# A decoder layer on one core: batch 0's q is copied to the heads by selection matmuls, its row maxima reach the scores head by head, and the bias and context jobs move

### What does this kernel compute?

```python
# 1. self-attention, 8 query heads of 16, one k and one v for all heads
q = einsum('btc,qcd->bqtd', x, Wq); k = x @ Wk; v = x @ Wv
wei = softmax(where(causal, einsum('bqtd,bsd->bqts', q, k) * C**-0.5, -inf))
x = layernorm(x + einsum('bqts,bsd->btqd', wei, v).reshape(b, t, -1) @ Wp + bp)
# 2. autocorrelation attention to a context of 77 rows (padded with zeros to 512)
q = x @ Wq + bq; k = pad(ctx @ Wk + bk); v = pad(ctx @ Wv + bv)
corr = irfft(Re(qf)*Re(kf) - 1j*Im(qf)*Im(kf))       # qf, kf = rfft over time
w, delay = top_k(mean of corr over channels, 12)       # per sequence
x = layernorm(x + (sum_k softmax(w)_k * roll(v, -delay_k)) @ Wo + bo)
# 3. quantised gated feed-forward, 4-bit weights, 16-bit activations
x = layernorm(x + ffn(x))
```

### What does the change do?

Batch 0 alone gets q another way: the identity matrix, copied into a bf16 tile `spread`, selects one head's 16 rows and repeats them, in three accumulating matmuls per head (one per part), and ScalarE (VectorE for head 3) copies the 96 rows from PSUM into `qstack`. The first half's maxima rows are turned by 16 small matmuls, one head at 32 partitions, and ScalarE writes each head's three rows into `qstack` itself. q, k and v of batches 0 and 1 and the remaining heads stand between the first max units; two warm-up groups (8 and 4 matmuls) go. Three more of the second half's max units stand in score slots, and its rows are turned in slot 6, not 4. Batches 1 to 3 still pass q through DRAM, one copy out and six reads back in place of three copies out of repeated data. The context keys are made transposed, with their bias added by ScalarE, multiplied by the query weights before the cosine table and not after it, so that one 512-column f32 matmul for each batch goes, and their sums over time come from a VectorE reduction. `dft`, `x`, the biases and `xT` of batch 2 are loaded later, on SP's queue. Cut to its core:

```diff
-FIRST_SLOTS = [-1] * (NMAX + 7) + [0, 0, 1, 1]
+FIRST_SLOTS = [-1] * (NMAX + 4) + [0, 0, 1, 1, 2, 2, 3]
...
-    MAX_AT.setdefault(FIRST_SLOTS[_m] if _k < 2 else SLOTS * _k - MAX_LEAD + _i, []).append((_k, _i))
+    MAX_AT.setdefault(FIRST_SLOTS[_m] if _k < 2 else SLOTS * _k - MAX_LEAD + _i + 2 * (_k == 2), []).append((_k, _i))
...
-PE_ONCE = {5: [("ctx_kf", 0)], 7: [("ctx_z", 0)], 8: [("ctx_kf", 1)], 10: [("ctx_z", 1)], 18: [("ctx_kf", 2)],
-           20: [("ctx_z", 2)], 21: [("ctx_kf", 3)], 23: [("ctx_z", 3)],
...
+PE_ONCE = {5: [("ctx_vT",)], 7: [("ctx_kq",)], 9: [("ctx_vo",)], 10: [("ctx_z", 0)], 14: [("ctx_z", 1)], 20: [("ctx_z", 2)],
+           23: [("ctx_z", 3)],
...
-ROWS_AT = {4: 1} | {SLOTS * k - 9: k for k in range(2, HALVES)}
+ROWS_AT = {6: 1} | {SLOTS * k - 9: k for k in range(2, HALVES)}
...
-FIRST_JOBS = [("q", 0), ("k", 0), ("v", 0), ("ctx_k",), ("ctx_vT",), ("ctx_vo",), ("q", 1), ("k", 1)]
-START_JOBS = FIRST_JOBS + [("max_rows", 0)]
+FIRST_JOBS = [("q", 0), ("k", 0), *(("spread", h) for h in range(6))]
+BESIDE = {(0, 0): ("spread", 6), (0, 1): ("spread", 7), (0, 3): ("q", 1), (0, 6): ("v", 0), (0, 9): ("k", 1),
+          (1, 0): ("first_rows",), (1, 2): ("ctx_kT",)}
+START_JOBS = FIRST_JOBS + list(BESIDE.values())
...
-START_BANKS = [6, 7, 0, 1, 2, 5]
+START_BANKS = [6, 7, 2, 5, 0, 1, 6, 7, 2, 5, 0, 1, 7, 6, 5]
...
-    banks = [START_BANKS[n % 6] for n in range(len(START_JOBS))]
+    banks = START_BANKS[:]
...
+FREES = {"q": 0, "k": 0, "first_rows": G}
...
+        spread = early_w[:, 0:3 * NH * NS // 2].bitcast(BF16).rearrange("p (n h m) -> p n h m", n=3, h=NH)
...
         def _(sp):
             def part_out(b, n):
-                if n == 2 and b == 0:
-                    sp.wait_ge(q3_first, 1)
-                else:
-                    sp.wait_ge((q1_made, q2_made, q3_made)[n], b + (n < 2))
-                r, k = Q_PART.index(n), Q_PART.count(n)
-                a, d = qpart[b % 2][n][:, :], qdram[b, r]
-                sp.dma_start(bass.AP(tensor=d.tensor, offset=d.offset, ap=[[T, P], [P * T, k], [1, T]]),
-                             bass.AP(tensor=a.tensor, offset=a.offset, ap=[a.ap[0], [0, k], [1, T]]))\
-                    .then_inc(q_in_dram[n], 16)
+                sp.wait_ge((q1_made, q2_made, q3_made)[n], b + (n < 2))
+                sp.dma_start(qdram[b, n], qpart[b % 2][n][:, :]).then_inc(q_in_dram[n], 16)
             def part_back(b, n):
-                sp.wait_ge(q_in_dram[n], 16 * (b + 1))
+                sp.wait_ge(q_in_dram[n], 16 * b)
...
-                sp.dma_start(qstack[b % 3][D * r:D * (r + k), :, :], qdram[b, r:r + k].rearrange("r d h q -> (r d) h q"))\
-                    .then_inc(q_landed[b % 3], 16)
+                d = qdram[b, n]
+                for i in range(r, r + k):
+                    sp.dma_start(qstack[b % 3][D * i:D * (i + 1), :, :], d.rearrange("(d h) t -> d h t", d=D))\
+                        .then_inc(q_landed[b % 3], 16)
...
+            sp.wait_ge(s_x[0], 16)
+            sp.dma_start(xT[:, 1, :], xT_in[:, T:2 * T]).then_inc(s_x[1], 16)
...
+            bounce(1)
+            sp.dma_start(dft[:, 0, :], dft_in[0:P, :]).then_inc(s_dft0, 16)
+            max_rows(1)
+            sp.dma_start(xT[:, 2, :], xT_in[:, 2 * T:3 * T]).then_inc(s_x[2], 16)
...
-            sp.dma_start(xT[:, 1, :], xT_in[:, T:2 * T]).then_inc(s_x[1], 16)
-            bounce(0)
-            bounce(1)
-            max_rows(0)
-            max_rows(1)
+            sp.dma_start(x[:, :, :, :], x_in.rearrange("b (n p) c -> p b n c", p=P)).then_inc(s_xn, 16)
+            sp.dma_start(dft[:, 1:NT, :], dft_in[P:T, :].rearrange("(n p) f -> p n f", p=P)).then_inc(s_dft, 16)
...
+                elif kind == "spread":
+                    landed(act, job)
+                    s.activation(qstack[0][0:NS, job[1], :], src[0:NS, :], ACT.Copy).then_inc(freed(job), 1)
...
-                elif kind == "ctx_kf":
...
+                elif kind == "ctx_kT":
...
-                    s.activation(kf0[:, b, 0:1], src[:, 0:1], ACT.Copy)
-                    s.activation(kfT[b % 2][:, :], src, ACT.Copy).then_inc(freed(job), 1)
...
+                    s.activation(ckT[:, :, :], src[:, 0:B * S2].rearrange("p (b s) -> p b s", b=B), ACT.Identity, bias=bk[:, 0:1])\
+                        .then_inc(freed(job), 1)
+                elif kind == "ctx_kq":
+                    landed(act, job)
+                    s.activation(kq[:, :, :], src[0:S2, :].rearrange("p (b c) -> p b c", b=B), ACT.Copy).then_inc(freed(job), 1)
...
+            def first_row(h):
+                if h < G - 1:
+                    act.wait_ge(first_rows_filled, h + 1)
+                else:
+                    landed(act, ("first_rows",))
+                a = bank(("first_rows",))
+                s.activation(qstack[0][NS:NM, h, :], a[32 * h:32 * h + 3, :], ACT.Copy).then_inc(freed(("first_rows",)), 1)
...
+            second_part(("q", 0))
...
-            second_part(("q", 0))
...
-            for job in (("v", 0), ("ctx_vT",), ("q", 1), ("k", 1)):
-                side(job)
+            for h in range(G - 1):
+                side(("spread", h))
+            for h in range(G, NH):
+                side(("spread", h))
+            side(("q", 1))
...
-            second_part(("k", 1))
-            side(("ctx_vo",))
-            act.dma_start(dft[:, :, :], dft_in.rearrange("(n p) f -> p n f", p=P)).then_inc(s_dft, 16)
-            act.dma_start(xT[:, 2, :], xT_in[:, 2 * T:3 * T]).then_inc(s_x[2], 16)
-            act.dma_start(x[:, :, :, :], x_in.rearrange("b (n p) c -> p b n c", p=P)).then_inc(s_xn, 16)
-            side(("max_rows", 0))
+            side(("v", 0))
+            side(("k", 1))
+            first_row(0)
+            first_row(1)
...
+                if n + 2 < G:
+                    first_row(n + 2)
+            side(("ctx_kT",))
+            second_part(("k", 1))
...
+                elif kind == "spread":
+                    landed(dve, job)
+                    v.tensor_copy(qstack[0][0:NS, job[1], :], src[0:NS, :]).then_inc(freed(job), 1)
...
+            dve.wait_ge(s_ident, 1)
+            a = ident[:, :]
+            for n in range(3):
+                r, k = Q_PART.index(n), Q_PART.count(n)
+                for i in range(r, r + k):
+                    ins = v.tensor_copy(spread[:, n, :, D * i:D * (i + 1)],
+                                        bass.AP(tensor=a.tensor, offset=a.offset, ap=[a.ap[0], [1, NH], [NH, D]]))
+            ins.then_inc(spread_made, 1)
...
-            side(("k", 0))
...
+            side(("k", 0))
...
-            side(("q", 1))
-            side(("k", 1))
-            side(("ctx_k",))
-            k_last(1)
+            side(("spread", G - 1))
...
+            def context_sums():
...
+                v.tensor_reduce(kf0[:, :, 0], ckT[:, :, :], AX.X, ALU.add).then_inc(kf0_made, 1)
...
                 for unit in MAX_AT.get(n, []):
...
+                    if unit == (0, 6):
+                        side(("q", 1))
+                    if unit == (1, 1):
+                        side(("k", 1))
+                    if unit == (1, 5):
+                        k_last(1)
+                    if unit == (1, NMAX - 1):
+                        context_sums()
...
-                if u % SLOTS == 0:
-                    pe.wait_ge(m_landed, 16 * (n // SLOTS + 1))
+                if n < G:
+                    pe.wait_ge(freed(("first_rows",)), free_count(ORDER[("first_rows",)]) - G + 1 + n)
+                elif n >= SLOTS and u % SLOTS == 0:
+                    pe.wait_ge(m_landed, 16 * (n // SLOTS))
...
-                if i == 0 and k % 2 == 0:
-                    pe.wait_ge(q_landed[b % 3], 48 * (b // 3 + 1))
-                    pe.wait_ge(k_made, b + 1)
+                if i == 0:
+                    if k == 0:
+                        done(pe, ("spread", G - 2))
+                        done(pe, ("spread", G - 1))
+                    elif k == 1:
+                        done(pe, ("spread", NH - 1))
+                    elif k % 2 == 0:
+                        pe.wait_ge(q_landed[b % 3], 16 * NR * (b // 3 + (b % 3 > 0)))
+                    if k % 2 == 0:
+                        pe.wait_ge(k_made, b + 1)
...
+                elif kind == "spread":
+                    for i in range(3):
+                        pe.wait_ge((q1_made, q2_made, q3_first)[i], 1)
+                        if i == 0:
+                            pe.wait_ge(spread_made, 1)
+                        last = mm(misc[0:NS, :], spread[:, i, job[1], :], qpart[0][i][:, :], start=(i == 0), stop=(i == 2))
+                elif kind == "first_rows":
+                    pe.wait_ge(mparts_made, 1)
+                    for h in range(G):
+                        for t in range(NT):
+                            last = mm(misc[32 * h:32 * h + 3, P * t:P * (t + 1)], mparts[0][:, t, :, h], identb[:, :],
+                                      start=True, stop=True)
+                        if h < G - 1:
```

(124 more changed lines are left out.)

11 lines of the change are left out of this document (1 added, 10 removed).

### Where does the old version spend its time?

How to read it: one execution, slowest core, us unless ns; L and a number is a source line. 1 busy time by engine, 2 the same in 40 slices (tenths; PEclk the granted TensorE clock), 3 DMA queues, 4 the chain that set the end, 5 groups by cost and what they waited for, 6 DMA issues and landing times.

```text
span 266.4 us, 3455 instructions
## 1 busy us (share of the span) xinstructions
PE 199.2 (75%) x1161; PEld 105.4 (40%) x1164; DVE 186.1 (70%) x419; ACT 141.3 (53%) x246; POOL 76.6 (29%) x106
## 2 busy tenths in 40 slices
PE   6968889989998999999968798635999600205980
PEld 2522434544654355644533523433444200102880
DVE  2558755574878757774673276796767999898992
ACT  2440055666766346643872201128698995797344
POOL 3020071222124502240225030054001489400083
PEclk9995579999999989998899989975799985555896
DMA  6579703044003630000000000200000000000013
GB/s 183 165 199 279 200 0 104 29 136 103 4 0 119 160 120 4 1 6 0 2 2 0 0 0 4 74 25 1 1 0 0 0 0 0 0 0 0 4 39 119
DMA packets 9585, 13.87 MB, mean 52 GB/s; under 512 B 956, under 2 KB 6556, under 8 KB 9184
## 3 DMA queue, kind: packets, MB, share of 16 engines
q1 hardware_dynamic: 8112, 11.21, 15.1%
q10 hardware_dynamic: 1456, 2.44, 3.2%
HBM read 9.35 MB, written 4.20 MB: 51 GB/s over the span
## 4 chain that ended last, share of the span: by engine, by line
PE 57%; DVE 27%; issue 9%; POOL 2%; DMA 2%; ACT 2%; ACTq 0%; POOLq 0%; DVEq 0%
PE ps L1097 7%; PE ps L1082 6%; PE ps L1107 6%; PE ps L1263 5%; DVE mneg L735 4%; PE ps L1275 4%; PE ps L1060 4%; DVE early_q L970 3%; PE ps L1181 3%; PE ps L1044 3%; PE ps L1098 2%; DVE stats L750 2%; DVE amax L965 2%; PE ps L1118 2%; DVE early_x L991 2%
## 5 line engine op out<-in xcount | busy, mean ns | idle before, releaser
L735 DVE TENSOR_REDUCE mneg<-ps 128x1 f32<-128x384 f32 (+3 forms) x88 | 54.2, 638 | 29.3 <-PE ps L1098 28.8
L531 ACT ACTIVATE early_p<-ps 128x384 f32<-128x384 f32 (+1 forms) x96 | 47.5, 526 | 35.1 <-PE ps L1060 21.9
L1097 PE MATMUL ps<-kstack,early_q 96*128 96x128 bf16 (+3 forms) x128 | 38.6, 338 | 7.1 <-DVE mneg L735 4.5
L487 POOL TENSOR_SCALAR_AFFINE_SELECT early_p<-early_p 128x512 f32<-128x512 f32 (+1 forms) x24 | 20.0, 834 | 61.6 <-ACT early_p L531 61.6
L1098 PE MATMUL ps<-maskb,identb 128*128 128x128 bf16 x128 | 27.9, 241 | 0.0
L1247 PE MATMUL ps<-ident,amax 128*128 128x128 f32 x10 | 3.6, 456 | 30.2 <-DVE amax L930 30.2
L1082 PE MATMUL ps<-early_p,vaug 128*32 128x512 f32 (+3 forms) x256 | 23.1, 457 | 1.4 <-POOL early_p L487 1.4
L1060 PE MATMUL ps<-early_q,kstack 99*128 99x512 bf16 (+1 forms) x64 | 23.1, 388 | 0.0
L1263 PE MATMUL ps<-early_z,wT 128*128 128x512 f32 x48 | 21.8, 607 | 1.6 <-ACT early_p L676 1.5
L1097 PEld LDWEIGHTS ps<-kstack,early_q 96*128 96x128 bf16 x128 | 13.4, 105 | 23.6 <-DVE mneg L735 14.9
L462 POOL TENSOR_SCALAR veps<-mv 128x4 f32<-128x4 f32 x12 | 4.2, 347 | 64.7 <-DVE mv L753 64.5
(11 more groups left out here) (172 smaller groups left out, 417.8 us busy)
## 6 DMA issues: line engine op xcount, KB each, us to landing
q_parts<-q SPq DMA_DIRECT2D x4, 384.0 KB, 2.6
early_q<-q_parts SPq DMA_DIRECT2D x4, 384.0 KB, 4.9
q_parts<-q SPq DMA_DIRECT2D x4, 256.0 KB, 2.2
early_q<-q_parts SPq DMA_DIRECT2D x4, 256.0 KB, 3.8
early_x<-in_dft_dram ACTq DMA_DIRECT2D x1, 1024.0 KB, 7.1
early_x<-in_idft_dram SPq DMA_DIRECT2D x1, 1024.0 KB, 6.5
out_dram<-early_z SPq DMA_DIRECT2D x4, 256.0 KB, 2.3
early_xT<-in_xT_dram SPq DMA_DIRECT2D x3, 256.0 KB, 4.1
```

The costliest lines, as they stand in the source:

```text
L487: g.affine_select(out=v, in_=v, compare_op=ALU.is_ge, fill=0.0, base=0, pattern=pattern, channel_multiplier=-1).then_inc(probs_ready, 1)
L531: s.activation(probs[:, n % RING, 0:w], ps[:, n % AHEAD, 0:w], ACT.Exp, scale=SCALE).then_inc(exp_done, 1)
L735: v.tensor_reduce(mneg[g][:, t, h:h + n], ps[:, 3 + m % 2, 0:n * w].rearrange("p (h s) -> p h s", h=n), AX.X, ALU.max, negate=True).then_i ...
L1097: mm(o, qstack[b % 3][0:NS, h0 + h, P * t:P * (t + 1)], kstack[b % 3][0:NS, 0:w], start=True, stop=False)
```

### What were the times without the change?

| what | value |
|---|---|
| time, median of 3 runs | 267.94 us (267.6 to 270.29) |
| the profiled execution's own time | 268.1 us |
| its span | 266.4 us |
| TensorE busy, share of the span | 199.2 us, 75% |
| VectorE busy | 186.1 us, 70% |
| ScalarE busy | 141.3 us, 53% |
| GpSimd busy | 76.6 us, 29% |
| mean granted TensorE clock | 0.856 of full |
| chain that ended last, by engine | PE 57%, DVE 27%, issue 9% |

### What was predicted before the run?

It took the start to be bound by transfers, not arithmetic: scores about 6 us earlier, 1.5 us lost to moved max units and 1.5 us back in batch 0, in sum about 6.5 us, so 261.5 us (257.5 to 266.0).

### What happened to the run time?

Faster: a run takes 1.0% less time than it did.

The changed kernel takes 263.83 us (263.51 to 264.48, 4 runs) and the kernel before, beside it, 267.77 us (4 runs): a ratio of 0.9898, 95% interval 0.9849 to 0.9947. It is faster: by 3.9 us as the medians have it, by 2.7 us (1.4 to 4.0) as the ratio has it, where 6.5 were forecast. Ratios here are taken from the executions in the chip's faster state, so that they need not equal the quotient of two medians.

What follows compares the result with a forecast made beforehand.

Steps and rivals of the forecast that it cites:

- The start: Before the first scores: max units start near 13.5 us, five earlier; scores near 27.5 us, about 6 us earlier.
- the step that failed: Batch 0's attention: three moved max units cost about 1.5 us; four context matmuls going, less others coming in, give 1.5 back.
- its case for a slower kernel: Dense start stays at half clock, jobs cost double, later loads and rows stall score units: about 270 us; chance 0.06.
- The later stages only shift: After batch 0: the later stages are untouched and only shift, with no gain or loss of their own.

### Why was the prediction half right?

In short: in the traces the first exponential came 9.7 us sooner, and batch 0 behind it took 7.0 us longer, by waits of TensorE that the change itself brought there and by a slow clock behind two of them. The forecast had the first and put the second at nothing. With the first of these stops taken out alone (two of the four copies of maxima rows moved from ScalarE to VectorE), batch 0 took 4.5 us less behind its first exponential, and the kernel 262.1 us, 0.9798 of the time before.

**The start: right in kind, too small in size.** The forecast was that q without DRAM and rows without a DMA bring the first scores from 33.9 to 27.5 us. They came at 24.4. The max units started at 12.1 us, where 13.5 was forecast, and from there to the first scores it took 12.3 us, where 14 were forecast and the kernel before took 15.2. With the jobs between the max units the clock stayed at 1.00 up to 28 us, where the kernel before had 0.50 from 20 to 36 us; the forecast had only part of that stretch at full clock. That the gain needs the spread (the matmuls that copy batch 0's q to the heads) is shown by the kernel with batch 0's q sent through DRAM again and all else of the change kept: 272.1 us, 1.4% slower than the kernel before, against 1.0% faster with the spread. The two differ by about 2.5%, or 6.6 us (0.0246 of 268). That is the spread together with the order of jobs made for it, since without it TensorE stood idle for 10.3 us.

**Batch 0: the step that failed.** The forecast charged 1.5 us for three moved max units, credited 1.5 us for four context matmuls that go, took TensorE to have hardly a gap in batch 0, and so carried the lead through. In its place, from the first exponential to the copy of the heads that ends batch 0, the time rose from 34.11 to 41.07 us: 7 us lost. The sum of work was not the main mistake. With the rows of heads 2 and 3 copied by VectorE that stretch was 36.53 us, with 1.8 and 1.1 us of waits for two DMAs still in it, so by estimate the same work fits into about 33.6 us when nothing stops TensorE. (The 34.11 us of the kernel before hold 2.5 us at a clock of 0.50, so the work may have grown a little.) What was missed is that the change itself puts new waits before TensorE, or takes away the time that covered old ones:

- Between the first exponentials ScalarE writes two heads' maxima rows, 0.59 us each, and scores 2 and 3 wait for them: 2.0 us of waits, then the clock at 0.50 from 29 to 35 us. The kernel before has no such copies. Both copies on VectorE shorten the stretch from the first exponential to the copy of the heads that ends the first half batch by 2.8 us (25.08 to 22.28), and the kernel takes 0.9798 of the time before. Fillers in the same gap, with the waits as they were, shorten it by 1.1 us: that is the clock's share.
- q of batch 2 is read from its matmul at 46.9 us and back from DRAM at 63.2, after 16.3 us. TensorE is there at 60.6, after 13.8 us, waits 2.5 us, and gets the slow clock until 66. In the kernel before the same chain took 13.8 us, and TensorE came for it after 14.8. So of the wait, 2.5 us come from a longer chain and 1.0 us from a shorter time for it, less the 1.0 us that was to spare. In the longer chain the third of q's parts, made on GpSimd, starts 1.0 us later, and the last DMA out and back take 7.0 us (3.54 and 3.50) instead of 5.6; why two DMAs of the same 128 KB are slower was not tested. The change rewrote this path to one copy out and six reads back, where the forecast took the later batches as untouched. With that chain alone started sooner, the stretch to the end of batch 0 is 2.4 us shorter; the kernel took 262.85 us, 0.9789 of the time before, but its trace had lost the 2.4 us again by the last copy of the heads, to two slow stretches of the clock.
- The second half's rows go by DMA, and TensorE waits 1.1 us. They are turned in slot 6 instead of 4, so that 2.4 us lie between the turning and the need, where the kernel before had 6.0. The DMA of 12 KB takes 2.28 us on the chain. The Trainium skill, "DMA: Bandwidth & Descriptors", section "Anatomy of one DMA", gives about 2 us as the fixed part of a DMA on the path that it measures; the trace, on SP's queue, agrees. The forecast named this stall, but only in its case for a slower kernel. Turning the rows two slots sooner took the wait away, and its time (0.9908) shows no gain.

The intervals of the two edits that helped (0.9717 to 0.9879 with the row copies on VectorE, 0.9715 to 0.9863 with the q chain sooner) overlap that of the changed kernel (0.9849 to 0.9947) a little. For the first the trace tells them apart, its last copy of the heads coming 1.9 us sooner; for the second the trace shows the stop gone, and the gain in time is not beyond doubt. That both edits together would give their sum was not shown: the kernel with both and the rows turned sooner, but with the q chain moved in every batch, met a new wait of 2.2 us in batch 1 and took 264.50 us.

**"The later stages only shift": not so.** Batches 1 to 3 took 2.7 us less and what follows 1.1 us more. In batches 1 to 3 the profiled execution before had two slow stretches of the clock (97 to 102 and 125 to 129 us), that of the changed kernel none. The clock accounts for about all of the 2.7 us: with the q chain of batch 2 sooner there were two slow stretches in these batches too, and they took 79.16 us, as the 79.28 before; with batch 0's q through DRAM there were none, and they took 76.28, as the 76.57 of the changed kernel. After the last copy of the heads the changed kernel had the longer slow stretch (144 to 152 against 152 to 156 us). So 1.6 us of the 4.3 us between the two spans go with where the clock fell in these two executions, and whether that comes with the change is open.

### What carries over to other kernels?

When a stage is made to start earlier, list each chain that ends in it (a trip through DRAM, a small DMA, copies in order on another engine), those that the change adds or rewrites first, and compare its length with the time that is now left for it; a chain with no wait in the old trace can be the next limit. A stop of TensorE can cost twice, once for the wait and once for the clock behind it: 2.0 us of waits here brought a stretch at 0.50 that cost 1.1 us more, while a wait of 1.8 us in another of these kernels brought none. After the change, put the old and new milestones side by side: the lead at each says where it went.

### What was not expected of the hardware?

A copy of 3 partitions by 512 elements on ScalarE takes as long as one of 96 by 512, 0.59 us: writing a small result head by head makes it four copies of full length. One of each, from the kernel after:

```profile
13.41 0.59 ACT L576 ACTIVATE early_q<-ps 96x512 bf16<-96x512 f32 x1 [0.52 <-PE ps L1184]
...
25.27 0.59 ACT L632 ACTIVATE early_q<-ps 3x512 bf16<-3x512 f32 x1
```

The slow stretches of the clock are not all of one length. Behind the same stop the granted clock was 0.50 from 29 to 35 us in the changed kernel and from 28 to past 41 us in the one that only turned its rows sooner. TensorE was busy 5.91 of the 6 us in the first; in the second it was busy only half of the time from 31 to 32 and 0.59 us from 35 to 36. The Trainium skill, "TensorE: Matmul & The Clock Gate", section "The HAM clock gate", ties the half rate to idleness of TensorE. Here that fits the stops at 25 to 28 and 60 to 63 us. Whether it fits the kernel before at 97 us is open: there the clock falls in the second of two us in which TensorE was busy throughout, behind two in which it was busy 1.40 us, and it had no wait over 0.6 us from 85 us on:

```profile
94.00:96.00 2.00, 1.40 (x12) 0.75 (x9) 1.89 (x3) 1.47 (x3) 0.51 (x1) 1.00 0.66 242
96.00:97.00 1.00, 1.00 (x14) 1.00 (x14) 0.70 (x4) 0.00 (x0) 0.13 (x1) 1.00 0.11 41
97.00:98.00 1.00, 1.00 (x21) 0.53 (x18) 0.68 (x1) 0.00 (x0) 0.00 (x0) 0.87 0.00 0
98.00:100.00 2.00, 2.00 (x18) 1.00 (x10) 0.64 (x2) 1.35 (x4) 0.00 (x0) 0.50 0.00 0
```
